# Keys times values as split products in the unwoven steps, with biases laid by ScalarE

### Which function is being tuned?

```python
x = _ln(x, ln1_w, ln1_b)
qk = _silu(x @ Wqk.T + bqk)                      # 64 columns
v = _silu(x @ Wv.T + bv)                         # 512 columns
heads = qk[..., None, :] * gamma + beta
quad_q, lin_q, quad_k, lin_k = map(_rope, (heads[..., i, :] for i in range(4)))
...
attn = relu(quad_att) ** 2                       # within groups of 64
quad_out = einsum('bgij,bgje->bgie', attn, vg)
lin_kv = einsum('bgnd,bgne->bde', lk, vg) / n    # 64 x 512, summed over the batch
lin_out = einsum('bgnd,bde->bgne', lq, lin_kv)
out = (gate * (quad_out + lin_out)) @ Wo.T + bo
```

### Which lines change?

In a step that is not woven, `add_kv` no longer multiplies float32 keys by float32 values. VectorE splits the keys into a high (float32r) and a low part, stacked as 128 columns in `khl`; ScalarE copies the block's values to float32r `vh` and VectorE takes the rest into `vl`. TensorE makes two float32r products for each tile: stacked keys by `vh`, which fills both halves of `bank[7]`, and high keys by `vl`. At the end of the batch the two halves are added. In the woven steps the product is as before. In the unwoven steps (but for the first two tiles) the value bias is written to the bank by ScalarE ahead of the products, not by a product with ones. The biases of the queries and of the output are laid by one wider product instead of four or two.

```diff
@@ -96,6 +96,9 @@
         at = sb("at", [P, S], F32, c1)
         lq = sb("lq", [P, S], F32R, c1)
         wg = sb("wg", [P, KD, H], F32, c1)
+        khl = sb("khl", [P, TB, 2 * QK], F32R, c1)
+        vh, vl = sb("vh", [P, TB, H], F32R, c1), sb("vl", [P, TB, H], F32R, c1)
+        kv_b = prod[0][:, :, :, :].rearrange("p t h d -> p (t h d)")
         kvd, kvl = sb("kvd", [P, H], F32R, c1), sb("kvl", [P, H], F32R, c1)
 
         wo = sb("wo", [P, KH, D], F32, c1)
...
@@ -275,6 +279,23 @@
             return [0 <= m - s < NB for s in range(LAG + 1)]
 
         LAST = NC - 1
+
+        def split(g):
+
+            return not NB <= g < NB + LAG
+
+        def splits(g):
+
+            return sum(split(i) for i in range(g))
+
+        def laid(g, t):
+
+            return t >= 2 if g == 0 else not NB <= g < NB + LAG
+
+        def laid_to(g, t):
+
+            return sum(laid(i // TB, i % TB) for i in range(g * TB + t + 1))
+
 
         def cols(m):
...
@@ -675,6 +696,10 @@
                 if t == 0 and g >= 2:
                     act.wait_ge(st_vt[g % 2], 16 * (g // 2))
                 nc.scalar.activation(vt[g % 2][:, t, :], bank[t % 2][:, :], ACT.Silu).then_inc(a_v, 1)
+                ng, nt = (g, t + 2) if t < 2 else (g + 1, t - 2)
+                if ng // NB == g // NB and laid(ng, nt):
+                    act.wait_ge(a_v, g * TB + (t + 1))
+                    nc.scalar.activation(bank[t % 2][:, :], vb[:, :], ACT.Copy).then_inc(a_vb, 1)
 
             def first_a(b):
                 act.wait_ge(s_dve, SET["eps"])
...
@@ -703,14 +728,20 @@
                     silu_u(g + 1, 5)
                 for t in range(TB):
                     values(g, t)
+                act.wait_ge(p_kv, g * TB)
+                act.wait_ge(d_vl, splits(g))
+                act.wait_ge(a_v, g * TB + TB)
+                nc.scalar.activation(vh[:, :, :], vt[g % 2][:, :, :], ACT.Copy).then_inc(a_vh, 1)
                 if m < NB - 3:
                     sqrt_x(g + 3)
 
             def last_a(b):
 
                 act.wait_ge(p_kv, (b + 1) * (NB * TB))
+                nc.scalar.activation(kv_b[0:QK, :], bank[7][QK:2 * QK, :], ACT.Copy).then_inc(a_kvb, 1)
+                act.wait_ge(d_kvs, b + 1)
                 for q in range(2):
-                    nc.scalar.activation(kvd[q * QK:(q + 1) * QK, :], bank[7][0:QK, :], ACT.Copy, scale=1.0 / S).then_inc(a_kvd, 1)
+                    nc.scalar.activation(kvd[q * QK:(q + 1) * QK, :], kv_b[QK:2 * QK, :], ACT.Copy, scale=1.0 / S).then_inc(a_kvd, 1)
 
             def split_w(e, q):
...
@@ -1014,6 +1045,20 @@
                 nc.vector.tensor_tensor(h2, h2, prod[1][:, :, :, :], ALU.add) \
                     .then_inc(d_head, 1)
 
+            def key_split(g):
+
+                dve.wait_ge(p_kv, g * TB)
+                k_ = hr[g % 2][:, :, 3, :]
+                dve.wait_ge(d_head, g + 1)
+                nc.vector.tensor_copy(khl[:, :, 0:QK], k_).then_inc(d_kh, 1)
+                dve.wait_ge(d_kh, splits(g) + 1)
+                nc.vector.tensor_tensor(khl[:, :, QK:2 * QK], k_, khl[:, :, 0:QK].bitcast(F32), ALU.subtract).then_inc(d_kl, 1)
+
+            def value_low(g):
+
+                dve.wait_ge(a_vh, splits(g) + 1)
+                nc.vector.tensor_tensor(vl[:, :, :], vt[g % 2][:, :, :], vh[:, :, :].bitcast(F32), ALU.subtract).then_inc(d_vl, 1)
+
             def q_and_k(g):
 
                 dve.wait_ge(p_ta, g + 1)
...
@@ -1127,12 +1172,16 @@
                 if m < NB - 1:
                     rotate(g + 1)
                 scores(g)
+                key_split(g)
                 if m < NB - 3:
                     x_scale(g + 3)
+                value_low(g)
 
             def last_a(b):
+                dve.wait_ge(a_kvb, b + 1)
+                nc.vector.tensor_tensor(kv_b[QK:2 * QK, :], bank[7][0:QK, :], kv_b[0:QK, :], ALU.add).then_inc(d_kvs, 1)
                 dve.wait_ge(a_kvd, b * 2 + 2)
-                nc.vector.scalar_tensor_tensor(kvl[QK:2 * QK, :], bank[7][0:QK, :], 1.0 / S, kvd[0:QK, :].bitcast(F32),
+                nc.vector.scalar_tensor_tensor(kvl[QK:2 * QK, :], kv_b[QK:2 * QK, :], 1.0 / S, kvd[0:QK, :].bitcast(F32),
                                                ALU.mult, ALU.subtract).then_inc(d_kvl, 1)
 
             def split_w(e, q):
...
@@ -1514,12 +1563,12 @@
             def queries(g, bk):
 
                 pe.wait_ge(a_xt, g + 1)
+                nc.tensor.matmul(bank[bk][:, 0:TB * QK], ones_f, qb_f[:, :, :].rearrange("p t d -> p (t d)"), start=True,
+                                 stop=False, skip_group_check=True)
                 for t in range(TB):
-                    dst_ = bank[bk][:, t * QK:(t + 1) * QK]
-                    nc.tensor.matmul(dst_, ones_f, qb_f[:, :], start=True, stop=False)
                     for k in range(KD):
-                        ins = nc.tensor.matmul(dst_, xt[g % 2][:, k, t * P:(t + 1) * P], wq[:, k, :], start=False,
-                                               stop=(k == KD - 1))
+                        ins = nc.tensor.matmul(bank[bk][:, t * QK:(t + 1) * QK], xt[g % 2][:, k, t * P:(t + 1) * P], wq[:, k, :],
+                                               start=False, stop=(t == TB - 1 and k == KD - 1), skip_group_check=True)
                 ins.then_inc(p_u, 1)
 
             def add_kv(g):
...
@@ -1527,10 +1576,23 @@
                 m = g % NB
                 if g == 0:
                     pe.wait_ge(s_dve, SET["gb"])
+                if not split(g):
+                    for t in range(TB):
+                        pe.wait_ge(a_v, g * TB + (t + 1))
+                        if m == 0 and t == 0:
+                            nc.tensor.matmul(bank[7][:, :], ones_r[QK:QK + 32, :], vb_r[QK:QK + 32, :], start=True, stop=False,
+                                             skip_group_check=True)
+                        nc.tensor.matmul(bank[7][0:QK, :], hr[g % 2][:, t, 3, :], vt[g % 2][:, t, :], start=False,
+                                         stop=(m == NB - 1 and t == TB - 1), skip_group_check=True).then_inc(p_kv, 1)
+                    return
+                pe.wait_ge(d_kl, splits(g) + 1)
+                pe.wait_ge(d_vl, splits(g) + 1)
                 for t in range(TB):
-                    pe.wait_ge(a_v, g * TB + (t + 1))
-                    nc.tensor.matmul(bank[7][0:QK, :], hr[g % 2][:, t, 3, :], vt[g % 2][:, t, :], start=(m == 0 and t == 0),
-                                     stop=(m == NB - 1 and t == TB - 1), skip_group_check=True).then_inc(p_kv, 1)
+                    k_hi = khl[:, t, 0:QK]
+                    nc.tensor.matmul(bank[7][:, :], khl[:, t, :], vh[:, t, :], start=(m == 0 and t == 0), stop=False,
+                                     skip_group_check=True)
+                    nc.tensor.matmul(bank[7][0:QK, :], k_hi, vl[:, t, :], start=False, stop=(m == NB - 1 and t == TB - 1),
+                                     skip_group_check=True).then_inc(p_kv, 1)
 
             def turn_heads(g, m):
...
@@ -1550,10 +1612,13 @@
                 for t in range(TB):
                     if m > 0 or t >= 2:
                         pe.wait_ge(a_v, g * TB + (t - 1))
-                    nc.tensor.matmul(bank[t % 2][:, :], ones_r[:, :], vb_r[:, :], start=True, stop=False)
+                    if laid(g, t):
+                        pe.wait_ge(a_vb, laid_to(g, t))
+                    else:
+                        nc.tensor.matmul(bank[t % 2][:, :], ones_r[:, :], vb_r[:, :], start=True, stop=False, skip_group_check=True)
                     for k in range(KD):
                         ins = nc.tensor.matmul(bank[t % 2][:, :], xt[g % 2][:, k, t * P:(t + 1) * P], wv[:, k, :], start=False,
-                                               stop=(k == KD - 1))
+                                               stop=(k == KD - 1), skip_group_check=True)
                     ins.then_inc(p_v, 1)
 
             def score_products(g):
...
@@ -1708,12 +1773,12 @@
                 pe.wait_ge(d_og, g * KH + KH)
                 if has_prev:
                     pe.wait_ge(a_yo, g * 2)
+                nc.tensor.matmul(bank[4 + h][:, :], ones_r[:, :], ob_r[:, :, :].rearrange("p t d -> p (t d)"), start=True, stop=False,
+                                 skip_group_check=True)
                 for t in (2 * h, 2 * h + 1):
-                    dst_ = bank[4 + h][:, (t % 2) * D:(t % 2 + 1) * D]
-                    nc.tensor.matmul(dst_, ones_r[:, :], ob_r[:, :], start=True, stop=False)
                     for k in range(KH):
-                        ins = nc.tensor.matmul(dst_, og[:, k, t * P:(t + 1) * P], wo[:, k, :], start=False,
-                                               stop=(k == KH - 1))
+                        ins = nc.tensor.matmul(bank[4 + h][:, (t % 2) * D:(t % 2 + 1) * D], og[:, k, t * P:(t + 1) * P], wo[:, k, :],
+                                               start=False, stop=(t % 2 == 1 and k == KH - 1), skip_group_check=True)
                 ins.then_inc(p_wo, 1)
 
```

(25 more changed lines are left out.)

### What did one profiled run look like?

The page is one execution under the profiler, slowest core; times in us unless marked ns, Lnnn a source line. Parts: engine busy times, 40 slices in busy tenths (PEclk is TensorE's granted clock), DMA queues, the critical chain, the costliest instruction groups (busy, mean ns, idle before and its releaser), DMA issues.

```text
span 1762.7 us, 30320 instructions
## 1 busy us (share of the span) xinstructions
PE 1598.8 (91%) x11005; PEld 1388.5 (79%) x11005; DVE 999.1 (57%) x3034; ACT 916.0 (52%) x1694; POOL 968.1 (55%) x730
## 2 busy tenths in 40 slices
PE   4999999978999999888889999999999999999920
PEld 4555777655556777788889999999999999999920
DVE  5453148888842467765635555555555555555547
ACT  2342355564432566755435555555555555555545
POOL 2432014766885137653545767677677767776630
PEclk8999999988999999989999999999999999999965
DMA  4233334644447245444355677776886766766566
GB/s 159 96 132 119 126 114 161 207 149 160 162 175 259 88 165 179 137 149 157 116 194 148 150 169 153 187 168 137 189 183 168 168 170 157 151 156 149 116 164 248
DMA packets 176372, 279.14 MB, mean 158 GB/s; under 512 B 38459, under 2 KB 123879, under 8 KB 170589
## 3 DMA queue, kind: packets, MB, share of 16 engines
q1 hardware_dynamic: 107088, 193.91, 33.5%
q0 software_dynamic: 63168, 73.94, 19.9%
q10 hardware_dynamic: 5968, 9.34, 1.9%
HBM read 144.47 MB, written 186.52 MB: 188 GB/s over the span
## 4 chain that ended last, share of the span: by engine, by line
PE 75%; DVE 10%; ACT 8%; issue 2%; DMA 2%; POOL 1%; ACTq 0%; POOLq 0%; SPq 0%; DVEq 0%
PE bank L1500 14%; PE bank L1502 14%; PE bank L1501 14%; PE bank L1555 6%; PE bank L1665 5%; PE bank L1597 5%; PE bank L1715 3%; PE bank L1532 3%; PE bank L1683 3%; DVE st L972 2%; ACT yt L962 2%; ACT row L771 1%; PE bank L1521 1%; DVE x2r L1454 1%; PE bank L1702 1%
## 5 line engine op out<-in xcount | busy, mean ns | idle before, releaser
L623 POOL DMA_INDIRECT y_d<-eo,sx x320 | 501.7, 1568 | 240.0 <-ACT eo L932 126.8
L1500 PE MATMUL bank<-eh,wh 128*128 128x256 f32 x1536 | 452.5, 295 | 0.0
L1502 PE MATMUL bank<-eh,wl 128*128 128x256 f32 x1536 | 437.0, 285 | 0.0
L1501 PE MATMUL bank<-el,wh 128*128 128x256 f32 x1536 | 436.6, 284 | 0.0
L494 POOL DMA_INDIRECT xe_d<-row,dsti x256 | 271.1, 1059 | 129.9 <-issue 73.8
L1500 PEld LDWEIGHTS bank<-eh,wh 128*128 128x128 f32 x1536 | 297.2, 193 | 0.0
L1501 PEld LDWEIGHTS bank<-el,wh 128*128 128x128 f32 x1536 | 297.1, 193 | 0.0
L1502 PEld LDWEIGHTS bank<-eh,wl 128*128 128x128 f32 x1536 | 296.2, 193 | 0.0
L1151 DVE TENSOR_TENSOR hf<-bank,sa 128x512 f32<-128x512 f32 x192 | 132.4, 690 | 191.2 <-ACT sa L728 191.2
L728 ACT ACTIVATE sa<-bank 128x512 f32<-128x512 f32 x192 | 114.6, 597 | 220.1 <-PE bank L1502 220.0
L1500 PE MATMUL bank<-wh,hh 128*128 128x256 f32 x768 | 218.8, 285 | 8.4 <-ACT ez L740 7.0
(11 more groups left out here) (197 smaller groups left out, 2872.0 us busy)
## 6 DMA issues: line engine op xcount, KB each, us to landing
xg<-xe_d SPq DMA_DIRECT2D x160, 289.0 KB, 3.1
wld<-in_w SPq DMA_DIRECT2D x96, 256.0 KB, 4.8
vt_d<-vt SPq DMA_DIRECT2D x16, 1024.0 KB, 4.3
vt<-vt_d SPq DMA_DIRECT2D x16, 1024.0 KB, 8.0
xa<-in_x SPq DMA_DIRECT2D x16, 512.0 KB, 4.1
xt_d<-xt SPq DMA_DIRECT2D x16, 512.0 KB, 3.4
xt<-xt_d SPq DMA_DIRECT2D x16, 512.0 KB, 5.7
xb<-in_x SPq DMA_DIRECT2D x16, 512.0 KB, 5.4
```

Source lines behind the costliest of these rows:

```text
L623: pool.indirect_dma_start(y_d, bass.IndirectOffsetOnAxis(ap=sx[buf][:, t, 0:1], axis=0), eo[buf][:, t, :], None, bounds_check=NT - 1, oob_ ...
L1500: nc.tensor.matmul(dst_, ah, bh, start=start, stop=False, **kw)
L1501: nc.tensor.matmul(dst_, ah, bl, start=False, stop=False, **kw)
L1502: return nc.tensor.matmul(dst_, al, bh, start=False, stop=stop, **kw)
```

### What were the times without the change?

| | |
|---|---|
| median of 3 runs | 1762.97 us (1762.08 to 1763.81) |
| the profiled execution | 1764.51 us, span 1762.7 us |
| mean granted TensorE clock | 0.954 |
| TensorE matmul busy | 1598.8 us, 91% |
| VectorE, ScalarE, GpSimd busy | 999.1, 916.0, 968.1 us |
| chain that ended last | PE 75%, DVE 10%, ACT 8% |
| keys times values (L1532) in 0 to 210 us | 29.2 us busy, 64 records |
| value bias (L1553) in 0 to 210 us | 23.8 us busy, 32 records |

### What did the forecast say?

TensorE sets the pace in unwoven steps; 5.3 us idle against 3.1 us saved in eleven steps, plus two ends, gives near +27 us, and a clock loss another 25 us, somewhat more likely than not: 1806 us, range 1782 to 1830.

### Faster or slower?

Change in run time: +2.8%.

| | before | changed |
|---|---|---|
| median | 1762.53 us (1759.15 to 1763.81) | 1810.60 us (1808.61 to 1812.64) |
| ratio | 1 | 1.0276 (95%: 1.0257 to 1.0295) |
| the profiled execution, span | 1764.51 us, 1762.7 us | 1811.18 us, 1809.4 us |
| mean granted TensorE clock | 0.954 | 0.936 |

A forecast was written before the change was run, and what follows sets the result against it.

The forecast's parts named there:

- The gap: In unwoven steps, ahead of the split sum: it starts near 7.5 us instead of 2.2, 5.3 us of new idle time.
- What is saved: Per unwoven step on TensorE: sum 3.65 to near 1.8 us, value biases 0.9, query bias about 0.4; 3.1 us less.
- The saving on the sum: Keys-times-values sum: four full-precision products, 3.65 us, become eight fast products of about 0.2 us, near 1.8 us.
- The clock: Each new gap halves TensorE's speed for about 5 us: 2 to 2.5 us per step, 25 us; somewhat likelier than not.
- The sum of the terms: Eleven unwoven steps: 5.3 us idle against 3.1 us saved, 2.1 us each; with the two ends near +27 us.
- The two ends of the stage: At the two ends of the stage: about 3 us more each.
- a little: In the woven part: a little time won, no size given.
- The other outcome that it named: Low halves ready within the 2.2 us, TensorE stays full: 11 steps save 3.1 us each, about 1728 us; chance 0.05 faster.

### Why was the prediction right, and where it was off?

The prediction said that the kernel slows from 1763 us to 1806 us (1782 to 1830), because TensorE waits for the operands of the split sum; it took 1810.6 us. The main cause of the outcome is the wait that the change puts into TensorE's fixed order. The split sum of a block stands 2.2 us behind that block's last value product, and its low half `vl` comes 7.5 us behind it. Twelve such waits add up to 65.8 us, and they halve TensorE's clock for the sum behind them. With the same work left on ScalarE and VectorE, but the full-precision sum in its old place, so that TensorE waits for none of that work, the kernel took 1750.8 us: 60 us less than with the wait.

- **The gap.** The prediction chained Silu, a laid bias, `vh`, the Sqrt table load, the root, the scale and `vl`, and came to 5.3 us of idle time. The trace has 5.35 to 5.36 us behind the first five blocks, where x is scaled too, and 4.5 to 5.7 us elsewhere but for one of 9.40 us. The estimates of 1.7 us for `vh` and 2.3 us for `vl` were 1.90 and 2.28 us. This step held.
- **What is saved.** The prediction had 0.9 us for the value biases and 0.4 us for the query bias. Values went from 7.96 us to 7.02 us (98.16 to 106.12 us before, 106.78 to 113.80 us now), and queries from 2.60 us to 2.17 us where the clock is at 1.00; with the whole split taken back and the biases kept, the kernel took 1743.9 us in steps of 15.80 us, 1.4 us less than 17.2. The saving on the sum, 3.65 us to 1.8 us, was right only at full clock: with the gap filled by idle products it was 1.9 us. In the changed kernel the sum always ran behind a gap at a granted clock of 0.50 to 0.55 and took 3.4 to 3.6 us, where the full-precision sum took 3.58 us, so it saved next to nothing.
- **The clock.** The prediction gave the clock's loss 2 to 2.5 us per step and only a little more than an even chance. It came behind all twelve waits for `vl`. With 24 idle products in each gap the clock stayed at 1.00 and the kernel took 1790.7 us, 20 us less though it did more. The prediction's 25 us was somewhat high. That a gap lowers the clock was in the trace before: 5.93 us of idle time, then 3.62 us for products of 1.88 us. The Trainium skill, page "TensorE: Matmul & The Clock Gate", section "HAM oscillation — how this bites in real kernels", tells of a loop whose every iteration waits and so starts every time at the lower clock; this trace agrees, with twelve waits and a clock of 0.50 to 0.55 in the sums behind them. The same page's section "Wait — 56ns, not 53.3ns?" gives 426.7 ns from start to start for 512 columns at 1.2 GHz; this trace has 427 ns.
- **The sum of the terms.** Gap, savings and clock together made a step 4.1 to 4.6 us longer in the prediction, for eleven steps; the eleven unwoven steps grew by 45.1 us, 4.1 us each. Errors hide in that. Only ten of them have a split sum: the first unwoven step of the second batch adds the last woven block, which isn't split, and became 1.1 us shorter. The other ten grew by 4.6 us each. One of their sums waited 9.40 us, because VectorE had first waited 5.11 us for the load of x; the prediction had all gaps alike. The two ends of the stage cost 4.4 and 4.5 us instead of 3 us each. That 1806 us came within 5 us is partly luck: without the clock the terms give 1790 us and with it 1815 us, and the forecast stands between the two by its chance for the clock; errors on both sides then cancelled.
- **What was missed on the other side.** The first scores came 5.4 us earlier than before, and the stretch of stage B and the woven steps was 4.3 us shorter, where the prediction had only "a little". At the start, the clock was back at full rate by the first value products, where before the first tile's took 3.62 us; why it rose earlier was not tested.
- **The other outcome that it named.** It said that low halves in time would give 1728 us. This step failed. With the sum moved behind the next block's values the kernel took 1767.2 us, and with `vl` also made earlier 1763.9 us, not 1728 us. The reason is that the added work then sits in other loops. In the first of these VectorE made `vl` behind a 4.44 us wait for the load of x. In the second GpSimd's pass over the heads took 4.29 us beside `vl` instead of 2.35 us, which made rotation, scores and head turns late. The prediction counted TensorE's work alone, 14.1 us a step; with `vl` made earlier a step of the first batch was 15.5 us. Two more costs stand beside that. The four steps of the second batch took 70.8 us, where 3.1 us saved in each would have made 53 us of the 65.4 us of before; one of them had a wait of 4.11 us for the rotated heads and ran on at the lower clock, from a cause that was not isolated. And each batch's last sum still waited for `vl`, so that the two ends took 9.2 us each, as in the changed kernel, and not 4.7 us.

### What carries over to other kernels?

A product made cheaper by splitting its operands needs those operands earlier, so its price is read from the time at which the last of them lands, on the path through every engine's fixed order, against the place where TensorE consumes it. If it comes later, move the consumer back by a block or leave the split out; here the biases alone won 1% and the split lost it again and more. An idle gap of TensorE may have to be priced twice, once for its length and once for the lower clock of what stands behind it; a fast product behind such a gap may cost as much as the slow one did. Here it was so behind all gaps of 4.5 to 9.4 us, while behind a wait of 1.43 us a product still took 0.23 us.

### What did the runs show of the hardware?

- GpSimd slowed beside VectorE's `vl` (two operands in SBUF, 2.28 us): the normalisation of four tiles took 4.14 us instead of 2.17 us, the pass over the heads 4.29 us instead of 2.35 us, and `vl` itself 2.77 us when GpSimd had begun first. The Trainium skill, page "SBUF — State Buffer", section "SBUF: two separate sides", says that a VectorE instruction with two SBUF inputs and a GpSimd instruction that reads SBUF exclude each other: whichever starts first keeps the ports that they share until it ends. The added 1.9 to 2.0 us on GpSimd agree, as `vl` ran on for about 2.1 us after GpSimd's instruction had started.
- A float32r product of 512 columns took 0.427 us from start to start at 1.2 GHz and 0.23 us at 2.4 GHz, so a little over half.
- More work on TensorE made the kernel faster: 288 idle products in the gaps took the kernel from 1810.6 us to 1790.7 us.
